# Places of side work set per unit in a two-direction selective-scan kernel, and the head's one-hots shared by two engines

## The edit

The integers of the place tables, which held for all units, become triples, one place for unit 1, 2 and 3 each, and nearly all of them move, as do the places in EXPERT_AT and BACK_AT. In the head, the one-hots of the rows go from VectorE to GpSimd. The columns' spread on TensorE and their one-hots on VectorE are cut in two halves: the first spread stands behind the input projection and no longer ahead of it, the second half of the one-hots behind the convolutions; the spread uses half of decay_ps. The copy of c_t goes from VectorE to ScalarE, the first unit's bc and dtr copies stand ahead of a silu, and the loads of out_w, w_out, b_out and w_ffn are issued behind the first B and C spreads.

```diff
--- before.py
+++ after.py
@@ -65,20 +65,21 @@
 SA, CA, GA, SB_, CB_, GB = range(6)
 
 
-PE_AT = dict(turn_x=-12, w_in=-9, x0=-5, x1=-5, dtr=1, bc=2, dt0=3, dt1=4, z0=8, z1=9)
-ACT_AT = dict(norm_x=-13, modulate=-10, gelu=-8, x0=-3, x1=-2, silu=1, dtr=3, bc=4, dt=6, z0=10, z1=11)
-DVE_AT = dict(stats_x=-15, conv0=-1, conv1=-1)
-POOL_AT = dict(factors_x=-12, inputs=12)
+PE_AT = dict(turn_x=(-12, -9, -11), w_in=(-11, -8, -3), x0=(-1, -5, -5), x1=(-3, 0, -4), dtr=(0, 3, 1), bc=(1, 3, 3), dt0=(2, 4, 4), dt1=(5, 4, 6), z0=(10, 9, 9), z1=(11, 9, 6))
+
+ACT_AT = dict(norm_x=(-14, -12, -18), modulate=(-7, -10, -4), gelu=(-10, -7, -3), x0=(-11, -2, -3), x1=(-2, -1, -2), silu=(-1, 0, 0), dtr=(3, 2, 3), bc=(3, 3, 5), dt=(5, 5, 6), z0=(11, 11, 10), z1=(11, 12, 9))
+
+DVE_AT = dict(stats_x=(-21, -16, -9), conv0=(-2, -1, -3), conv1=(-1, -1, -2))
+
+POOL_AT = dict(factors_x=(-20, -12, -13), inputs=(8, 13, 13))
 
 GATE_AT = (3, 5)
 
-EXPERT_AT = dict(max=14, exp=16, scale=18, scaled=20, turn=24, copy=24, mix=(25, 25, 25, 25), weigh=27,
-                 part=(29, 33, 37), rest=(34, 38), turn_w=(41, 41, 41, 41), copy_w=(43, 43, 43, 43))
-
-BACK_AT = dict(join=(10, 10), stats=(11, 11), factors=(13, 13), norm=(13, 13), turn=(14, 14), affine=(15, 15),
-               attention=(14, 14), residual=(16, 16), factors2=(18, 18), norm2=(18, 18), turn2=(18, 18),
-               affine2=(20, 20), cut=20, rest=20, cut2=21, rest2=21, logits=(19, 19), gates=20, gap=23, share=24,
-               gates2=27, pick=22, copy_pick=24, turn_gate=30, copy_gate=32, value=32, product=32)
+EXPERT_AT = dict(max=11, exp=13, scale=15, scaled=18, turn=23, copy=23, mix=(24, 24, 24, 24), weigh=26, part=(31, 36, 37), rest=(32, 36), turn_w=(40, 40, 40, 40), copy_w=(41, 41, 41, 41))
+
+BACK_AT = dict(join=(10, 10), stats=(12, 12), factors=(13, 13), norm=(12, 12), turn=(12, 13), affine=(14, 15), attention=(13, 15), residual=(15, 15), factors2=(17, 17), norm2=(17, 18), turn2=(18, 18), affine2=(19, 19), cut=19, rest=19, cut2=22, rest2=21, logits=(18, 20), gates=21, gap=25, share=26, gates2=30, pick=23, copy_pick=23, turn_gate=32, copy_gate=31, value=32, product=30)
+
+
 BACK_END = UNITS * STEPS + 16
 
 POOL_LAG = 3
@@ -296,7 +297,7 @@
         c_sb = y_t[FWD][0:N_SEQ, 0, :]
         mod_sign = y_t[FWD][0:N_SEQ, 1:3, :]
         weighted = first_picked[:].rearrange("p j t -> p (j t)").rearrange("p (c s) -> p c s", s=P)
-        col_bc = decay_ps[:].rearrange("p k s t -> p (k s t)")
+        col_bc = decay_ps[:, 0].rearrange("p s t -> p (s t)")
         product_part = h[:].rearrange("p k s t -> p (k s t)")[:, 0:SPLIT * NCH * T // 2].bitcast(BF16)\
             .rearrange("p (i c t) -> p i c t", i=SPLIT, c=NCH)
         picked_in = (first_picked[:, 0:JB], first_picked[:, JB:2 * JB], u[FWD][:], dt[FWD][:])
@@ -336,6 +337,7 @@
         weights_made = sem("weights_made")
         cols_spread = sem("cols_spread")
         cols_ready = sem("cols_ready")
+        rows_split = sem("rows_split")
         rows_ready = sem("rows_ready")
 
         bank_made = sem("bank_made")
@@ -501,9 +503,9 @@
                 sp.dma_start(in_w_sb[:, d, :, DI:], in_w[:, d, :, DI:]).then_inc(front_loaded[5], 16)
             made(sp, "w_in", 0)
             sp.dma_start(x_in, x_seq[1]).then_inc(x_loaded, 16)
+            spread(0, range(2))
             for dst, src in ((out_w_sb[:], out_w), (w_out_sb[:], w_out), (b_out_sb[:], b_out), (w_ffn_sb[:], w_ffn)):
                 sp.dma_start(dst, src).then_inc(out_w_loaded, 16)
-            spread(0, range(2))
             sp.wait_ge(mod_read, 2)
             sp.dma_start(rows_dram.rearrange("b g f -> b (g f)"), mod_rows.rearrange("b g f -> b (g f)"))\
                 .then_inc(rows_stored, 16)
@@ -529,6 +531,13 @@
                                    col(d, DD, JB)[:, :, None].broadcast_to([P, JB, P]), ALU.mult)\
                     .then_inc(diag_ready, 1)
 
+            def pick_rows():
+
+                pool.wait_ge(rows_split, 1)
+                for c in range(NCH):
+                    last = pool.tensor_scalar(row_pick[:, c, :], iota_f[:], row_f[:, c:c + 1], None, ALU.is_equal)
+                last.then_inc(rows_ready, 1)
+
             def norm_factors(var, rstd, off, steps, count, n):
 
                 pool.tensor_tensor(rstd[:], var[:, 0, :], minus_half[:, 0:n], ALU.pow).then_inc(steps, 1)
@@ -562,6 +571,9 @@
                     pool.wait_ge(first_u, k)
                 elif k == 0:
                     pool.wait_ge(u_ready, un)
+                if s == 1:
+
+                    pool.wait_ge(first_w, 1)
                 if s == 1 or j == 0:
 
                     pool.wait_ge(b_loaded[q % 2], 16 * ((NQ * un + q) // 2 + 1))
@@ -647,6 +659,7 @@
             pool.wait_ge(small_loaded, 16)
             diagonals(FWD)
             diagonals(BWD)
+            pick_rows()
             for s in range(STEPS * UNITS):
                 if s:
                     times_b(s // STEPS, s % STEPS)
@@ -809,6 +822,7 @@
                     was_read(act, f"dt{k // 2}", un)
                 if s == 0:
                     act.wait_ge(neg_a_ready, 1)
+                    act.wait_ge(cols_ready, 2)
                 if s == 1:
 
                     act.wait_ge(second_x_read, 2)
@@ -964,6 +978,9 @@
             act.wait_ge(c_loaded_in, 16)
             act.activation(c_sb, c_sb, ACT.Silu).then_inc(c_ready, 1)
             act.preload_act_table_set("gelu_and_others")
+            act.wait_ge(mod_made, 1)
+            act.activation(c_t[:], y_ps[:, 3, 0:FB * N_SEQ].rearrange("p (f b) -> p f b", b=N_SEQ), ACT.Copy)\
+                .then_inc(c_ready, 1)
             normalise_x(0)
             modulate(0)
             act.wait_ge(small_loaded, 16)
@@ -979,9 +996,9 @@
             begin_conv(1, 0)
             silu_x(0, 1)
             begin_conv(1, 1)
-            silu_x(1, 0)
             copy_bc(0)
             copy_dtr(0)
+            silu_x(1, 0)
             silu_x(1, 1)
             act.preload_act_table_set("softplus")
             for c in range(2):
@@ -1051,9 +1068,6 @@
                 early = un == 1 and which == 0
                 if not early:
                     bank_free(pe, name, un)
-                elif c == 0:
-
-                    pe.wait_ge(cols_ready, 1)
 
                 was_read(pe, "w_in", m)
                 dst = halves(name, un) if which else x_bank(un, c)
@@ -1090,11 +1104,15 @@
                         if half:
                             last.then_inc(bank_made, 1)
 
-            def spread_columns():
-
-                pe.wait_ge(cols_made, 1)
-                for c in range(NCH):
-                    last = pe.matmul(col_bc[:, c * P:(c + 1) * P], col_b[:, c:c + 1].broadcast_to([P, P]), ident_b[:],
+            def spread_columns(half):
+
+                if half:
+                    pe.wait_ge(cols_ready, 1)
+                else:
+                    pe.wait_ge(cols_made, 1)
+                for c in range(NCH // 2):
+                    at = half * NCH // 2 + c
+                    last = pe.matmul(col_bc[:, c * P:(c + 1) * P], col_b[:, at:at + 1].broadcast_to([P, P]), ident_b[:],
                                      start=True, stop=True)
                 last.then_inc(cols_spread, 1)
 
@@ -1178,7 +1196,7 @@
 
                 bank_free(pe, f"pick{g}", m)
                 if g == 0:
-                    pe.wait_ge(cols_ready, 1)
+                    pe.wait_ge(cols_ready, 2)
 
                     pe.wait_ge(h2_cut, 4 * (m + 1))
                 for jj in range(2):
@@ -1288,12 +1306,13 @@
             pe.wait_ge(mod_w_loaded[0], 16)
             mod_columns(range(2 * SA, 2 * SA + 4))
             turn_x(0)
-            spread_columns()
             pe.wait_ge(front_loaded[0], 16)
             input_projection(0)
+            spread_columns(0)
             pe.wait_ge(front_loaded[1], 16)
             inner(0, 0, 0)
             inner(0, 0, 1)
+            spread_columns(1)
             pe.wait_ge(front_loaded[2], 16)
             inner(1, 0, 0)
             inner(1, 0, 1)
@@ -1557,11 +1576,12 @@
                 chain(dve.tensor_tensor(acc[:, t, :], out_bank(m, t), gates_bc[:, 1, :], ALU.mult))
                 dve.tensor_tensor(acc[:, t, :], acc[:, t, :], x1[m][:, t, :], ALU.add).then_inc(acc_made, 1)
 
-            def pick_columns():
-
-                dve.wait_ge(cols_spread, 1)
+            def pick_columns(half):
+
+                dve.wait_ge(cols_spread, half + 1)
+                part = slice(half * NS // 2, (half + 1) * NS // 2)
                 for f in range(FB):
-                    last = dve.tensor_scalar(col_pick[:, f, :], col_bc, part_f[:, f:f + 1], None, ALU.is_equal)
+                    last = dve.tensor_scalar(col_pick[:, f, part], col_bc, part_f[:, f:f + 1], None, ALU.is_equal)
                 last.then_inc(cols_ready, 1)
 
             def split_index():
@@ -1574,13 +1594,7 @@
                 dve.tensor_single_scalar(row_i[:], idx_i[:], D.bit_length() - 1, ALU.arith_shift_right)
```

(24 more changed lines are left out.)

## The computation

```python
# x: (16, 256, 256) sequences, tokens, features
mod = (_silu(c) @ wmod).reshape(16, 6, 1, -1)
sa, ca, ga, sb, cb, gb = (mod[:, i] for i in range(6))
h = _layernorm(x) * (1 + ca) + sa
x = x + ga * attn(h)                       # two mamba passes, below
h = _layernorm(x) * (1 + cb) + sb
x = x + gb * ffn(h)
...
def _mamba(x, in_w, conv_w, conv_b, xproj_w, dt_w, dt_b, A_log, D, out_w):   # DI 512, DS 16
    xi, z = jnp.split(jnp.einsum('bld,ed->ble', x, in_w), 2, axis=-1)
    xi = _silu(_dw_conv(xi, conv_w, conv_b))                                  # 4 taps
    xdb = jnp.einsum('bld,ed->ble', xi, xproj_w)
    dtr, Bm, Cm = xdb[..., :DTR], xdb[..., DTR:DTR + DS], xdb[..., DTR + DS:]
    dt = jax.nn.softplus(jnp.einsum('blr,dr->bld', dtr, dt_w) + dt_b)
    y = _selective_scan(xi, dt, Bm, Cm, -jnp.exp(A_log), D)   # h = exp(dt A) h + dt x B; y = h C
    return jnp.einsum('bld,ed->ble', y * _silu(z), out_w)
def attn(x):
    h = _gelu(x @ w_in.T + b_in)
    r = _mamba(h, fm...) + flip(_mamba(flip(h, 1), bm...), 1) + h
    return _layernorm(r, ln_g, ln_b) @ w_out.T + b_out
def ffn(xt):                                                  # 8 experts, 2 chosen, NS 2048 entries
    logits = clip(xt @ gate_w.T, -50, 50)
    rw = softmax(top2(logits))
    weighted = (softmax(expert_atom_weights) @ atoms) * sigmoid(importance)
    rows, cols = mask_idx // H, mask_idx % H
    vals = einsum('tk,tks->ts', rw, weighted[top_idx])
    contrib = segment_sum((xt[:, cols] * vals).T, rows, H)
    return xt @ W.T + contrib.T
```

## Where the time went without the edit

| | before |
|---|---|
| median of 3 runs | 363.72 us (362.49 to 364.64) |
| profiled execution, its own time | 362.32 us |
| its span (slowest core) | 360.5 us |
| busy PE / DVE / ACT / POOL | 292.4 / 274.4 / 218.8 / 265.7 us |
| GpSimd dt x B (L573), x63 | 148.7 us, mean 2382 ns |
| GpSimd product with C (L585), x32 | 76.1 us, mean 2377 ns |
| VectorE scans (L1441), x64 | 146.1 us |

### Profiler output for the unedited kernel

One profiled execution on the slowest core, in us unless ns is written; L12 is line 12 of the kernel. 1 busy time (PEld: TensorE's weight loads), 2 busy tenths in 40 slices (PEclk: granted clock), 3 DMA queues, 4 the chain that ended last, 5 costly groups with the idle time before them and its releaser, 6 DMA issues.

```text
span 360.5 us, 4378 instructions; the slowest of 8 cores (357.3 to 360.5 us)
## 1 busy us (share of the span) xinstructions
PE 292.4 (81%) x1471; PEld 236.3 (66%) x1471; DVE 274.4 (76%) x340; ACT 218.8 (61%) x496; POOL 265.7 (74%) x163
## 2 busy tenths in 40 slices
PE   2899281999949786998879299776799999899895
PEld 2766141888727565886668188555588878768674
DVE  3994799559799989449995935999998878534672
ACT  4377457777677676166749761897568506625570
POOL 5100797499999999399999974999999964810163
PEclk9999767799969995599999879998899999999999
DMA  7994808204124033002303140312204000000100
GB/s 191 284 303 88 187 1 179 63 0 120 52 67 117 25 91 88 35 29 87 105 13 117 58 122 0 116 49 71 102 15 104 0 0 2 1 2 0 46 0 31
DMA packets 10097, 26.69 MB, mean 74 GB/s; under 512 B 1173, under 2 KB 3608, under 8 KB 9882
## 3 DMA queue, kind: packets, MB, share of 16 engines
q1 hardware_dynamic: 10070, 26.40, 26.7%
q10 hardware_dynamic: 4, 0.00, 0.0%
HBM read 25.74 MB, written 0.66 MB: 73 GB/s over the span
## 4 chain that ended last, share of the span: by engine, by line
POOL 26%; PE 23%; DVE 20%; ACT 14%; issue 12%; DMA 4%; SPq 0%; DVEq 0%; POOLq 0%
POOL h L573 16%; POOL h L585 7%; PE y_ps L1128 7%; ACT decay_ps L827 6%; DVE decay_ps L1441 5%; PE work_ps L1142 4%; DVE xi L1425 3%; PE decay_ps L1226 3%; DVE h L1441 2%; DMA bc_all<-bc_scratch 2%; PE work_ps L1259 2%; DVE h L1454 2%; PE work_ps L1063 2%; DMA idx_i<-idx_dram 1%; DVE row_pick L1582 1%
## 5 line engine op out<-in xcount | busy, mean ns | idle before, releaser
L573 POOL TENSOR_TENSOR h<-u,bc_all 128x1024 f32<-128x1024 f32 x63 | 148.7, 2382 | 42.3 <-DMA bc_all<-bc_scratch 28.0
L1128 PE MATMUL y_ps<-h,ident 128*128 128x256 f32 x512 | 125.6, 396 | 0.5 <-POOL h L585 0.5
L1128 PEld LDWEIGHTS y_ps<-h,ident 128*128 128x128 f32 x512 | 100.9, 201 | 16.6 <-issue 1.2
L827 ACT ACTIVATE decay_ps<-dt,neg_a 128x255 f32<-128x255 f32 x256 | 105.8, 459 | 7.2 <-DVE h L1441 7.0
L1441 DVE TENSOR_TENSOR_SCAN h<-decay_ps,h 128x1024 f32<-128x1024 f32 x32 | 73.0, 2282 | 17.9 <-ACT decay_ps L827 10.7
L1441 DVE TENSOR_TENSOR_SCAN decay_ps<-decay_ps,h 128x1024 f32<-128x1024 f32 x32 | 73.1, 2284 | 7.6 <-ACT decay_ps L827 4.7
L585 POOL TENSOR_TENSOR h<-h,bc_all 128x1024 f32<-128x1024 f32 x32 | 76.1, 2377 | 0.2 <-DVE h L1441 0.2
L1454 DVE TENSOR_TENSOR h<-decay_ps,bc_all 128x1024 f32<-128x1024 f32 x32 | 39.2, 1225 | 2.2
L1063 PE MATMUL work_ps<-h_t,in_w_sb 128*128 128x256 f32 x112 | 27.9, 400 | 5.7 <-ACT z L771 4.6
L617 POOL TENSOR_TENSOR h<-first_picked,h 128x512 bf16<-128x512 f32 x8 | 10.6, 1349 | 27.1 <-ACT h L877 27.1
L1063 PEld LDWEIGHTS work_ps<-h_t,in_w_sb 128*128 128x128 f32 x112 | 22.1, 200 | 9.6 <-ACT z L771 5.0
(11 more groups left out here) (183 smaller groups left out, 374.6 us busy)
## 6 DMA issues: line engine op xcount, KB each, us to landing
bc_all<-bc_scratch SPq DMA_DIRECT2D x32, 512.0 KB, 4.5
in_w_sb<-in_w_dram SPq DMA_DIRECT2D x4, 512.0 KB, 12.0
h<-wmod_dram SPq DMA_DIRECT2D x1, 1024.0 KB, 14.5
out_w_sb<-out_w_dram SPq DMA_DIRECT2D x1, 1024.0 KB
xproj_sb<-xproj_dram SPq DMA_DIRECT2D x1, 640.0 KB, 11.7
x_buf<-x_dram SPq DMA_DIRECT2D x2, 256.0 KB, 7.6
h<-wmod_dram SPq DMA_DIRECT2D x1, 512.0 KB, 5.7
dt_w_sb<-dt_w_dram SPq DMA_DIRECT2D x1, 512.0 KB, 12.7
```

Of the source, the lines that this page charges most:

```text
L573: pool.tensor_tensor(states(s), u[d][:, j:j + 1, :].broadcast_to([P, SQ, T]), b_all[:, q % 2], ALU.mult).then_inc(w_done, 1)
L827: last = act.activation(decay_ps[:, k % 2, i, lo:hi], dt[d][:, j, lo:hi], ACT.Exp, scale=neg_a[:, d, j, SQ * q + i:SQ * q + i + 1])
L1128: last = pe.matmul(y_ps[:, j, :], ident[:], states(s)[:, i, :], start=False, stop=(q == NQ - 1 and i == SQ - 1), skip_group_check=True)
```

## Timing with the edit

Change in run time: -4.8%.

| | before | changed |
|---|---|---|
| median | 363.27 us (362.49 to 364.64) | 346.48 us (344.89 to 350.92) |
| ratio to before, 95% interval | | 0.9515 (0.9484 to 0.9546) |
| span of the profiled execution | 360.5 us | 344.2 us |
| first product on GpSimd to end of its last product with C | 38.53 to 294.64 us | 39.92 to 280.92 us |
| from there to the end | 65.9 us | 63.3 us |

The changed kernel is 16.8 us faster, and the two profiles differ by 16.3 us. The head is 1.4 us longer (39.92 against 38.53), the stretch between GpSimd's first and last product 15.1 us shorter (241.0 against 256.1), the tail 2.6 us shorter. In some executions pairs of cores were granted a lower TensorE clock (about 0.87 of full speed): the ratios leave these out, and where a kernel had too few others, called undisturbed, the spans of its cores granted more than 0.9 are compared.

A forecast was written before the change was run, and what follows sets the result against it. GpSimd was taken to bound the kernel between head and back stage, with gains in its idle gaps and the head. The sum 363.7 - 1.8 - 5 - 1 + 1.5 = 357.4 us was set at 358.0, range 351.5 to 364.5.

The forecast's parts named there:

- GpSimd's gap of 6.75 us at 68 us: GpSimd's sums stand behind turn_x, waiting at step 4 for a bank freed at step 6; moved to step 7, 5 us less.
- Gap of 5.92 us at 152 us: GpSimd idle while TensorE is full for 15 us at clock 0.55; new places nearly as close together, 1 us less.
- Gaps of 2.48 and 3.09 us at 218 and 222 us: GpSimd's factors wait for statistics now a step later on VectorE, first norm a step earlier on ScalarE; 1.5 us more.
- Head: Before GpSimd's products: column spread off the input projection's path 0.8 us, bc copy ahead of a silu 1.0; 1.8 us less.
- the 0.8 counted: In the head: of the column spread's 1.71 us ahead of the input projection on TensorE, 0.8 us counted as gain.
- Tail: The part behind step 63, said to keep its order; no term in the sum.
- The slower end that was feared: Units 2 and 3: parts ahead of their releasers open two stalls of about 6 us, giving 367 us; chance slower 0.13.

## Review

### Why the prediction was right in direction and too small in size

Forecast were 358.0 us and a range of 351.5 to 364.5 us; measured were 346.48 us, ratio 0.9515. What was right: GpSimd bounds the kernel between head and back stage, at 2.35 us for a product with hardly a gap, and the change is worth what it takes out of GpSimd's idle time. That went from 20.1 to 6.1 us, 14.0 of the 16.3 us by which the profiled spans differ. With the new tables of places alone the kernel took 346.37 us, with the new head alone 362.17 us, against 363.35 us for the kernel before. The main cause is the order of the side work in TensorE's program: at four places it waited, 17.6 us in all, for a half of the PSUM tile work_ps which ScalarE frees later in its own program, and the sums that release GpSimd's buffers stood behind. What failed are terms of the forecast's sum, the largest of them with the wrong sign:

- **GpSimd's gap of 6.75 us at 68 us, counted as 5 us faster.** The mechanism was named rightly: the transposes of the second sequence's input wait for a bank that ScalarE reads at step 6. Its size was cut to 5 us without a row for that. The whole gap went; with this one number changed (step 4 to 7) the kernel took 355.51 us, 7.8 us less and almost half of the gain.
- **Gap of 5.92 us at 152 us, counted as 1 us faster.** This step failed. The gap was read as TensorE being full at a granted clock of 0.55 with z projections, expert mix and sums, and the new places looked as close together as the old. TensorE was full, but only after it had waited 4.61 us for ScalarE's read of the first z projection. In the changed kernel the mix stands ahead of both z projections, and the two gaps there are 3.4 us. The clock is the other half, and the forecast was right to name it. With the wait and a mix of 6.99 us the gap was 5.92 us; with the same wait and a mix of 4.08 us, on another core of the same execution, 2.92 us. With the mix ahead of both z projections and read by VectorE at step 26, so without the wait, it was 3.2 us on a core whose mix took 6.96 us and 0.97 us on one whose mix took 4.46 us. With VectorE reading the mix one step later than that, TensorE waited 4.7 us again and GpSimd stood 8.7 us idle. So order and half clock are worth 2 to 3 us each here, and the change removes the order's part.
- **Gaps of 2.48 and 3.09 us at 218 and 222 us, counted as 1.5 us slower.** This step failed most, by 6 us. The forecast followed only the last releaser, VectorE's statistics for the first sequence's norm, and saw them moved a step later. The statistics waited for the join (the projection of both directions' results on TensorE), which stood behind the transposes of the expert weights, which waited 5.84 and 1.01 us for banks that held z. With the 1.17 us ahead of them these gaps were 6.7 us. In the changed kernel the factors of this norm wait for nothing, so that the statistics stand a step later costs nothing; GpSimd's 2.2 us of idle time there are new, ahead of a factor of the second norm, which moved a step earlier.
- **Head, counted as 1.8 us faster.** It failed. B and C are copied 1.2 us earlier, but the load of B took 7.84 us instead of 6.66 us and ended at the same time, and GpSimd's first product now waits for VectorE's (the diff adds that wait, and the forecast passed over it): it starts 1.4 us later, not 1.8 us earlier. The input projection gained 0.6 us (13.23 against 13.81), close to the 0.8 counted.
- **Tail, counted as unchanged.** It is 2.6 us shorter on the slowest cores (63.3 against 65.9 us). 1.7 us of it lie ahead of the first dense product of the back stage, which starts 3.4 us after GpSimd's last product instead of 5.1. By core the changed kernel has 63.2 to 64.4 us and the one before 64.9 to 65.9. The forecast said that the tail keeps its order, but the last parts of the first sequence's back stage reach into it, and some moved: VectorE's products of the picked columns from step 64 of its program to 62, ScalarE's copy of the gates from 64 to 63, and the other way TensorE's transposes of the gates from 62 to 64. The back stage's table decides it: with all other new places but this table as before, the tail was 64.9 to 66.0 us again. Which of its entries does it was not tried.
- **The slower end that was feared**, new waits of about 6 us from parts that stand ahead of their releasers, did not come in the changed kernel, but it was real: with only three of the places changed a wait of 4.7 us came at once and cost nearly all that two of them gained (354.74 us, against 355.51 us with the first of them alone).

The Trainium skill, in "Perfetto Trace Analysis", section "Identifying the Most-Contended Engine", takes the engine with the highest occupancy as the one to optimize first, and judges TensorE not by the busy share of its matmuls but by MFU (the share of its peak rate that it reaches) and the busy share of its weight loads. In the kernel before this gives VectorE 76% (274.4 us), GpSimd 74% (265.7 us) and TensorE's weight loads 66% (236.3 us), so VectorE; the trace does not bear that out, since the gain is GpSimd's idle time between its products, and what took it out was the order of TensorE's work, with TensorE's busy time unchanged (292.4 and 292.0 us).

How the gain is shared depends on the order in which the places are moved. By the median span of the cores granted more than 0.9 of the clock, the kernel before has 358.3 us, with the transposes moved 350.9, with the mix and the weights' transposes ahead of the z projections too 350.2, with the mix read a step earlier 345.0, with the back stage's new places 342.7, and with all new places and the old head 342.4 us. Put back alone in the changed kernel, neither the reader of the mix (342.0 us) nor the back stage's places (340.5 us) cost anything against its own 342.4 us, so with the other places moved they are not needed. The spans 345.0 and 342.7 are from a second chip, where the kernel before had 358.6 us, and 342.0 and 340.5 from a third, where it had 358.8 us. Left open: which of the other places (convolutions, step sizes, statistics, copies of z) makes up for them, as these were not tried one by one.

### What to carry to other kernels

When an engine that bounds a loop idles, follow its releaser back through that engine's own idle times, until you reach a wait and not work: here "waits for the sum" was TensorE waiting for a PSUM bank. Compare cores as well: where one with the same wait has half the gap, the rest is something else, here the clock. With a ring of shared banks, write out the order of uses beside the step at which each reader stands in its program; a use whose bank is read a step or more later holds all that stands behind it, and one number moved was worth 7.8 us. Moving a part exchanges its bank partners, so trace each move again: a wait of 4.7 us came back at once when the reader of the new partner was left where it was. Not every such wait costs: in the changed kernel TensorE still waits for ScalarE's z three times (6.4 us ahead of the projections of B and C, 3.2 us and 1.8 us later), and GpSimd does not stand idle for it.

### What the runs showed of the hardware

At two places of the head GpSimd and VectorE held each other up. In the kernel before, GpSimd's first product of B began 0.1 us after VectorE's (38.42 us) and took 3.31 us, 0.96 us more than its usual 2.35 us; in the changed kernel, where it waits for VectorE's end, four such products take 9.25 us together instead of 10.22 us. So of the wait of 1.24 us that the change adds only 0.3 us are net. VectorE's timeline of the kernel before, beside that of the changed one, shows the other direction:

```profile
8.68 0.16 DVE L1574 TENSOR_SCALAR row_i<-idx_i 128x16 int32<-128x16 int32 x1
8.75 1.02 DVE L1575 TENSOR_SCALAR col_i<-idx_i 128x16 int32<-128x16 int32 x1
9.80 0.96 DVE L1576 CAST col_b<-col_i 128x16 bf16<-128x16 int32 x1
```

```profile
11.72 0.16 DVE L1594 TENSOR_SCALAR row_i<-idx_i 128x16 int32<-128x16 int32 x1
11.80 0.16 DVE L1595 TENSOR_SCALAR col_i<-idx_i 128x16 int32<-128x16 int32 x1
12.00 0.17 DVE L1596 CAST col_b<-col_i 128x16 bf16<-128x16 int32 x1
```

The same operation on 16 columns took 1.02 us while GpSimd's two products for the diagonals ran (8.67 to 10.73 us, about 1.03 us each) and 0.16 us behind them; only the first row, which begins 0.01 us after GpSimd's first product, has 0.16 us in both. The Trainium skill, "SBUF — State Buffer", section "Who interferes with whom", says that a VectorE instruction with two SBUF inputs contends with a GpSimd instruction that reads SBUF, and that with a cast or tensor_scalar in a two-port mode the one issued first blocks the other for its whole instruction. Both traces agree, with 3.31 against 2.35 us for the one and 1.02 against 0.16 us for the other, though no row says in which mode an instruction ran. The convolutions (5.28 us for twelve, one input from PSUM) took the same 5.28 us with GpSimd's one-hots beside them as without.

The one-hots of the rows took VectorE 4.28 us for sixteen and GpSimd 14.4 us, 922 ns each; in a stretch where GpSimd is idle until 38 us that cost nothing.

TensorE's granted clock fell to half after its wait in the kernel before. On core 0 it was 1.00 from 130 to 135 us, 0.66 from 135 to 140 us with 2.0 of 5 us busy, then 0.50 from 140 to 150 us although it was busy all the time. So a wait of 4.6 us was followed by 10 us of sums and products at 1.2 GHz instead of 2.4 GHz. It did not have to be: on core 3 the same wait of 4.61 us was followed by 0.79 from 140 to 145 us and 0.66 from 145 to 150 us, and GpSimd's gap was 2.92 us instead of 5.92. The Trainium skill, "TensorE: Matmul & The Clock Gate", section "What's actually happening", says that the throttled state is the default and that activity releases it; the fall after the wait agrees, while on core 0 the half clock lasted through 10 us in which TensorE was busy all the time.
